# Mixture-of-experts rows: weighted on leaving PSUM and scattered with addition into two DRAM sums

## The diff under test

The weights of the four choices are computed before the moves for the first eight tiles, and two parts per step for the others. Each moved row takes its weight along beside its destination, now a row of the sums (`row_0` is 32 times the partition, in place of `pair_0`). ScalarE's copy out of PSUM multiplies by that weight. The scatter becomes an indirect DMA that adds into one of two sums of 4224 rows in DRAM, in turns, and waits for the scatter before it into the same sum. The sums are first zeroed by two DMAs. Empty slots are added, as zeros, to rows behind the tokens. The end loads two sums, and adds them in groups of mostly four tiles.

```diff
--- before.py
+++ after.py
...
@@ -60,6 +58,7 @@
 LATER = [(a, a + PART) for a in range(FIXED, SLOT_TILES, PART)]
 assert LATER[-1][1] == SLOT_TILES
 WEIGHT_PARTS = 2 * TOPK + 2
+PARTS_PER_STEP = 2
 SHARED_FIRST = 4
 PLAN = [("shared", t) for t in range(1, 1 + SHARED_FIRST)]
 for _t in range(1 + SHARED_FIRST, TT):
@@ -102,7 +101,10 @@
 
 MOVES = 3
 RING = MOVES * TOPK
-ROW = D + 1
+ROW = D + 2
+SUMS = 2
+SUM_ROWS = TOKENS + P
+SUM_GROUPS = [(a, min(a + 4, TT)) for a in range(1, TT - 4, 4)] + [(29, 31), (31, 32)]
 BLANKS = 26
 OUTS = 8
 EIDS = 4
@@ -160,6 +162,7 @@
         sdn_w = sb("sdn_w", [P, 2, D])
         x_sb = sb("x_sb", [P, TT, D])
         slots_dram = nc.dram_tensor("slots_dram", (SLOT_TILES * P, ROW), F32).ap()
+        sums_dram = [nc.dram_tensor(f"sums_dram{i}", (SUM_ROWS, D), F32).ap() for i in range(SUMS)]
         xn = sb("xn", [P, 4, D])
         row_sb = sb("row_sb", [P, ROW_LEN])
         col_sb = sb("col_sb", [P, 4])
...
@@ -195,8 +198,7 @@
         sel = piece(1)
         hot_b = piece(2, 2).bitcast(BF16).rearrange("p (k t e) -> p k t e", k=TOPK, e=E)
 
-        load4 = gu_w[:, 0:2 * LOADS].rearrange("p (s e) c i -> p s (e c i)", s=LOADS
-                                               ).rearrange("p s (k d) -> p s k d", k=TOPK)
+        sums = gu_w[:, :].rearrange("p e c i -> p (e c i)").rearrange("p (m t d) -> p m t d", m=SUMS, d=D)
         small = sb("small", [P, 7, TT * GROUPS])
         idxf = sb("idxf", [P, TT, TOPK])
         e_row = sb("e_row", [P, 8, E])
...
@@ -331,7 +334,7 @@
         x_rest = x[:, ROWS:CTX, :].rearrange("b (q j) d -> q b (j d)", j=REST)
         out_rest = out[:, ROWS:CTX, :].rearrange("b (q j) d -> q b (j d)", j=REST)
         slot_tiles = slots_dram.rearrange("(u p) d -> p u d", p=P)
-        pair_tiles = pairs_dram.rearrange("(p t k) d -> p t (k d)", t=TT, k=TOPK)
+        sum_tiles = [m[0:TOKENS, :].rearrange("(p t) d -> p t d", t=TT) for m in sums_dram]
         tile_order = list(range(1, TT)) + [0]
 
         block = ctx.enter_context(nc.Block())
@@ -350,7 +353,7 @@
 
             sp.dma_start(sgu_w[:, :, :, :], sh_gate_up).then_inc(shared_w_in, 16)
             sp.dma_start(sdn_w[:, :, :], sh_down).then_inc(shared_w_in, 16)
-            sp.wait_ge(blank_made, 2)
+            sp.wait_ge(blank_made, 3)
             for u in range(0, SLOT_TILES, BLANKS):
                 sp.dma_start(slot_tiles[:, u:u + BLANKS, :],
                              blank[:, :].unsqueeze(1).to_broadcast([P, BLANKS, ROW])).then_inc(blanked, 16)
@@ -361,6 +364,9 @@
             for m in range(4):
                 e = slice(8 * m, 8 * m + 8)
                 sp.dma_start(dn_w[:, e], down[:, e]).then_inc(expert_w_in, 16)
+            for m in sums_dram:
+                sp.dma_start(m.rearrange("(p t) d -> p t d", p=P),
+                             blank[:, 0:D].unsqueeze(1).to_broadcast([P, SUM_ROWS // P, D])).then_inc(zeroed, 16)
 
             def load_tile(u):
 
@@ -391,24 +397,14 @@
             used_parts(sp, slots, part)
             sp.wait_ge(parts_scattered, 1)
 
-            def store(a, b):
-
+            for g, (a, b) in enumerate(SUM_GROUPS):
+                for m in range(SUMS):
+                    sp.dma_start(sums[:, m, a:b, :], sum_tiles[m][:, a:b, :]).then_inc(sums_in[g], 16)
+            for g, (a, b) in enumerate(SUM_GROUPS):
+                sp.wait_ge(tile_summed, g + 1)
                 sp.dma_start(out_rest[:, :, (a - 1) * D:(b - 1) * D],
                              x_sb[:, a:b, :].rearrange("p j d -> p (j d)")).then_inc(stored, 16)
-
-            for n in range(TT - 1):
-                if n >= LOADS:
-                    sp.wait_ge(tile_summed, n - LOADS + 1)
-                sp.dma_start(load4[:, n % LOADS].rearrange("p k d -> p (k d)"), pair_tiles[:, n + 1, :]
-                             ).then_inc(pairs_in[n % LOADS], 16)
-                for a, b in OUT_GROUPS:
-                    if b - 1 == n - LOADS + 1:
-                        store(a, b)
-            for a, b in OUT_GROUPS:
-                if b - 1 > TT - 1 - LOADS:
-                    sp.wait_ge(tile_summed, b - 1)
-                    store(a, b)
-            sp.wait_ge(stored, 16 * (1 + len(OUT_GROUPS)))
+            sp.wait_ge(stored, 16 * (1 + len(SUM_GROUPS)))
 
 
         @block.gpsimd
@@ -446,7 +442,8 @@
                 const(pool.affine_select(mask[:, :], mask[:, :], [[width, n]], ALU.is_ge, 0.0, base=width - 1,
                                          channel_multiplier=-1))
             pool.memset(blank[:, 0:D], 0.0).then_inc(blank_made, 1)
-            pool.iota(blank[:, D:ROW].bitcast(I32), [[0, 1]], base=PAIRS, channel_multiplier=0).then_inc(blank_made, 1)
+            pool.iota(blank[:, D:D + 1].bitcast(I32), [[0, 1]], base=TOKENS, channel_multiplier=1).then_inc(blank_made, 1)
+            pool.memset(blank[:, D + 1:ROW], 0.0).then_inc(blank_made, 1)
             inverse_root(ROOTS[0])
             const(pool.memset(batch_mask[:, :, :], 0.0))
             for g in range(4):
...
@@ -489,7 +486,7 @@
             pool.wait_ge(slots_ready, 1)
             pool.wait_ge(blanked, 16 * (SLOT_TILES // BLANKS))
             for n in range(TT - 1):
-                pool.wait_ge(ids_set, n + 1)
+                pool.wait_ge(ids_set, 2 * n + 2)
                 for k in range(TOPK):
                     r = n % MOVES * TOPK + k
                     pool.wait_ge(staged, n * TOPK + k + 1)
@@ -498,13 +495,17 @@
                                             out_offset=bass.IndirectOffsetOnAxis(ap=slot_i[:, at:at + 1], axis=0),
                                             in_=xg[:, r, 0:ROW], in_offset=None).then_inc(moved[r], 16)
 
+            pool.wait_ge(zeroed, 16 * SUMS)
+
             def scatter(u):
                 pool.wait_ge(y_ready, u + 1)
-                pool.indirect_dma_start(out=pairs_dram,
+                if u >= SUMS:
+                    pool.wait_ge(scattered[(u - SUMS) % OUTS], 16 * ((u - SUMS) // OUTS + 1))
+                pool.indirect_dma_start(out=sums_dram[u % SUMS],
                                         out_offset=bass.IndirectOffsetOnAxis(
-                                            ap=xg[:, u % RING, D:ROW].bitcast(I32), axis=0),
-                                        in_=yb[u % OUTS], in_offset=None, bounds_check=PAIRS - 1,
-                                        oob_is_err=False).then_inc(scattered[u % OUTS], 16)
+                                            ap=xg[:, u % RING, D:D + 1].bitcast(I32), axis=0),
+                                        in_=yb[u % OUTS], in_offset=None,
+                                        compute_op=ALU.add).then_inc(scattered[u % OUTS], 16)
 
             for u in range(FIXED):
                 scatter(u)
@@ -631,7 +632,8 @@
                 if kind == "expert":
                     act.wait_ge(y_done, s + 1)
                     wait_if(act, scattered[u % OUTS], 16 * (u // OUTS))
-                    act.activation(yb[u % OUTS], y_ps(s), ACT.Copy).then_inc(y_ready, 1)
+                    act.activation(yb[u % OUTS], y_ps(s), ACT.Copy, scale=xg[:, u % RING, D + 1:ROW]
+                                   ).then_inc(y_ready, 1)
 
             def steps_of(a, end):
 
@@ -1264,14 +1266,39 @@
             seq(dve.tensor_copy(slot_i[:, TOPK:], slot_f[:, 1:, :].rearrange("p t k -> p (t k)")))
             dve.sem_inc(slots_ready, 1)
 
+            sum4 = small[:, 6, 0:TT]
+            hot_score = cnt.rearrange("p (t e) -> p t e", e=E)
+
+            def weights(part):
+                g, part = divmod(part, WEIGHT_PARTS)
+                a, b = GROUPS_OF_TILES[g]
+                k, reduce = divmod(part, 2)
+                if k < TOPK and not reduce:
+                    seq(dve.tensor_tensor(hot_score[:, a:b], hot_b[:, k, a:b], sc3[:, a:b], ALU.mult))
+                elif k < TOPK:
+                    seq(dve.tensor_reduce(wts[:, a:b, k:k + 1], hot_score[:, a:b], AX.X, ALU.add))
+                elif not reduce:
+                    seq(dve.tensor_reduce(sum4[:, a:b], wts[:, a:b, :], AX.X, ALU.add))
+                    seq(dve.tensor_scalar(sum4[:, a:b], sum4[:, a:b], 1e-20, None, ALU.add))
+                else:
+                    seq(dve.reciprocal(sum4[:, a:b], sum4[:, a:b]))
+                    seq(dve.tensor_scalar(sum4[:, a:b], sum4[:, a:b], ROUTE_SCALE, None, ALU.mult))
+                    seq(dve.tensor_tensor(wts[:, a:b, :], wts[:, a:b, :],
+                                          sum4[:, a:b].unsqueeze(2).to_broadcast([P, b - a, TOPK]), ALU.mult))
+
+            for part in range(WEIGHT_PARTS):
+                weights(part)
+
             def set_ids(n):
 
                 r = n % MOVES * TOPK
                 if n >= MOVES:
                     for k in range(TOPK):
                         dve.wait_ge(moved[r + k], 16 * (n // MOVES))
-                ids = xg[:, r:r + TOPK, D:ROW].rearrange("p r a -> p (r a)").bitcast(I32)
```

(42 more changed lines are left out.)

## What the kernel has to compute

```python
x = x + attention(_layernorm(x), ...)      # touches the first 16 positions; the others get the bias ob
...
def _L0_ffn_ref(hidden_states, ...):        # called with _layernorm(x)
    topk_idx, topk_w = _route(tokens, router_weight, router_bias)   # TOP_K = 4, weights scaled to sum 2.5
    gate_vals = jax.nn.silu(jnp.einsum('th,eih->tei', tokens, gate_w))
    up_vals = jnp.einsum('th,eih->tei', tokens, up_w)
    expert_out = jnp.einsum('tei,ehi->teh', gate_vals * up_vals, down_w)
    sel = jnp.take_along_axis(expert_out, topk_idx[:, :, None], axis=1)
    mixed = (sel * topk_w[:, :, None]).sum(1)
    ...
    return mixed + shared
x = x + ffn(_layernorm(x), ...)
```

## Baseline

| what | value |
|---|---|
| time, median of 3 runs | 595.94 us (595.82 to 596.26) |
| profiled execution: time, span | 594.66 us, 592.9 us |
| busy: PE, DVE, ACT, POOL | 448.8, 291.9, 255.5, 291.4 us |
| granted TensorE clock, mean | 0.86; 1.00 from 165 to 530 us |
| 317 to 530 us, a scatter | POOL L503, 983 ns, x134 over the stage |
| 545 to 593 us | DVE busy 44.51 of 48 us, DMA share 0.91, 355 GB/s |
| one addition of the end | DVE L1384, 128x256 f32, 480 ns, x124 |
| a product and a reduction over 31 tiles of 32 (routing) | DVE L1259 1.74 us, L1263 1.20 us |
| fastest slices: loads at 103 to 133 us, the end | 375 and 417 GB/s; 409 GB/s |
| DMA in HBM, whole execution | 53.01 MB read, 58.60 MB written |

### Its profile

How to read it: one execution, slowest core, us unless ns; L and a number is a source line. 1 busy time by engine, 2 the same in 40 slices (tenths; PEclk the granted TensorE clock), 3 DMA queues, 4 the chain that set the end, 5 groups by cost and what they waited for, 6 DMA issues and landing times.

```text
span 592.9 us, 9220 instructions
## 1 busy us (share of the span) xinstructions
PE 448.8 (76%) x2264; PEld 339.0 (57%) x2264; DVE 291.9 (49%) x948; ACT 255.5 (43%) x705; POOL 291.4 (49%) x304
## 2 busy tenths in 40 slices
PE   0498654471898999999999999999999999970000
PEld 0397533320365656555678888888888888850000
DVE  3987377868584333333343332222222333225997
ACT  0177511103565555555425555555555555540000
POOL 4442110104777777777733566666655555660000
PEclk9969555565799999999999999999999999995555
DMA  8999999992223233223343555554455554528996
GB/s 232 254 271 260 264 273 251 375 417 102 99 98 106 100 108 108 102 104 108 107 141 106 163 157 162 153 165 145 149 148 159 168 162 149 172 80 316 409 409 239
DMA packets 60134, 110.97 MB, mean 187 GB/s; under 512 B 7977, under 2 KB 45356, under 8 KB 58160
## 3 DMA queue, kind: packets, MB, share of 16 engines
q1 hardware_dynamic: 47264, 76.67, 43.3%
q0 software_dynamic: 12384, 32.59, 15.7%
q10 hardware_dynamic: 432, 1.08, 0.5%
HBM read 53.01 MB, written 58.60 MB: 188 GB/s over the span
## 4 chain that ended last, share of the span: by engine, by line
PE 55%; DVE 20%; DMA 8%; ACT 7%; POOL 6%; issue 4%; SPq 0%; POOLq 0%; ACTq 0%; DVEq 0%
PE two_banks L847 28%; PE two_banks L884 10%; DVE x_sb L1384 8%; DMA slots_dram<-loopb,slot_i 6%; PE two_banks L825 5%; ACT loopb L603 4%; POOL slots_dram L497 3%; PE two_banks L854 3%; PE two_banks L679 2%; DVE stats L966 1%; PE two_banks L879 1%; PE two_banks L758 1%; PE two_banks L794 1%; PE two_banks L672 1%; DMA x_sb<-in_x 1%
## 5 line engine op out<-in xcount | busy, mean ns | idle before, releaser
L503 POOL DMA_INDIRECT pairs_dram<-routing,loopb x134 | 131.7, 983 | 97.7 <-issue 79.2
L497 POOL DMA_INDIRECT slots_dram<-loopb,slot_i x124 | 121.0, 976 | 44.4 <-issue 28.6
L847 PE MATMUL two_banks<-gu_w,loopb 128*128 x536 | 137.9, 380 | 0.0
L1332 DVE TENSOR_TENSOR loopb<-loopb,two_banks 128x128 f32<-128x128 f32 x134 | 38.5, 288 | 152.0 <-ACT loopb L626 152.0
L847 PEld LDWEIGHTS two_banks<-gu_w,loopb 128*128 128x128 f32 x536 | 91.5, 190 | 7.0
L617 ACT ACTIVATE loopb<-two_banks 128x256 f32<-128x256 f32 x165 | 62.5, 379 | 65.7 <-PE two_banks L825 65.7
L884 PE MATMUL two_banks<-dn_w,loopb 128*128 x268 | 80.1, 381 | 0.0
L603 ACT ACTIVATE loopb<-x_sb,shift,rstd 128x256 f32<-128x256 f32 x124 | 66.4, 591 | 18.7 <-DVEq L1265 12.4
L847 PE MATMUL two_banks<-sgu_w,loopb 128*128 128x512 f32 x124 | 64.2, 642 | 10.7 <-ACT loopb L617 10.4
L825 PE MATMUL two_banks<-ident,loopb 128*128 128x128 f32 x330 | 63.8, 276 | 2.2 <-ACT loopb L603 1.7
L626 ACT ACTIVATE loopb<-two_banks 128x128 f32<-128x128 f32 x166 | 45.7, 275 | 36.5 <-PE two_banks L847 36.3
(11 more groups left out here) (193 smaller groups left out, 519.6 us busy)
## 6 DMA issues: line engine op xcount, KB each, us to landing
slots_dram<-blank SPq DMA_DIRECT2D x6, 3341.0 KB, 36.5
loopb<-slots_dram SPq DMA_DIRECT2D x134, 128.5 KB, 2.2
gu_w<-pairs_dram SPq DMA_DIRECT2D x31, 512.0 KB, 6.5
gu_w<-in_gate_up SPq DMA_DIRECT2D x4, 2048.0 KB, 24.3
dn_w<-in_down SPq DMA_DIRECT2D x4, 1024.0 KB, 12.3
x_sb<-in_x SPq DMA_DIRECT2D x3, 1024.0 KB, 14.6
out<-x_sb SPq DMA_DIRECT2D x3, 1024.0 KB
pairs_dram<-routing,loopb POOLq DMA_INDIRECT x134, 2.5
```

Of the source, the lines that this page charges most:

```text
L497: pool.indirect_dma_start(out=slots_dram, out_offset=bass.IndirectOffsetOnAxis(ap=slot_i[:, at:at + 1], axis=0), in_=xg[:, r, 0:ROW], in_o ...
L503: pool.indirect_dma_start(out=pairs_dram, out_offset=bass.IndirectOffsetOnAxis(ap=xg[:, u % RING, D:ROW].bitcast(I32), axis=0), in_=yb[u % ...
L847: ins = pe.matmul(o, rows[:, c, :], w, start=(c == 0), stop=(c == KC - 1))
```

## Timing with the edit

Change in run time: +15.0%.

The kernel takes 684.25 us (681.11 to 686.26 over 10 runs) against 595.52 us before; the ratio is 1.1504, with a 95% interval of 1.1474 to 1.1533. The profiled execution has a span of 684.2 us, against 592.9 us before.

What follows compares the result with a forecast made beforehand. The prediction took the scatters' wait into the same sum to pace the expert stage at 1.85 us per tile, over TensorE's 1.63. Sum: 596 - 24 (end) + 5 (early) + 30 (stage) = 607 us; predicted 606 us, range 574 to 655.

Steps and rivals of the forecast that it cites:

- the length of a round: Expert stage: scatters into the same sum take 3.7 us for two tiles, 1.85 us per tile, adding 30 us.
- the plain scatter's own time to landing: Expert stage, scatter's wait: a plain scatter lands 2.5 us after its issue.
- The addition: Expert stage, adding scatter: also reading its destination from DRAM adds an estimated 0.9 us, between bounds of nothing and 2.2 us.
- The restart: Expert stage, GpSimd: it restarts 0.3 us after the landing of the scatter it waits for.
- a plain scatter's round of 2.8 us would fit in two tiles: Expert stage: landing after 2.5 us plus restart of 0.3 us fits in two tiles, 3.26 us.
- with a cheap addition the kernel would take 577 us: Expert stage: addition costs the DMA under 0.45 us, scatters stay hidden behind TensorE, about 577 us; chance of faster 0.42.
- TensorE would wait for output buffers in the whole stage: Expert stage: with scatters at 1.85 us per tile, TensorE waits for output buffers throughout.
- The end falls from 61 to 37 us: Kernel's end: two rows per token instead of four make it some 37 us instead of 61, -24 us.
- the two terms: Kernel's end: VectorE's 62 tile additions, about 30 us, and DMA transfers of sums and output, about 30 us at 409 GB/s.
- The early stage costs 5 us: Before the expert stage: weight parts ahead of the first ids, about 4 us, and zeroing, together put at +5 us.
- Direction: Whole kernel: chances of faster 0.42, same 0.04, slower 0.54.
- The upper bound for a round: Expert stage: a round of 5.0 us for two tiles would make 2.5 us per tile and +117 us.

## Afterwards

### Why the kernel became slower, and the stage by nearly four times what was forecast

The main cause is a chain on GpSimd. In each of the two sums, a scatter may be issued only when the last one into it has landed, and with the addition such a round takes 4.89 us for two tiles, 2.446 us per tile, where TensorE needs 1.62. Over 133 intervals that is 110 us, and the end gives back 23. With the addition left out and the wait kept, the kernel took 601.5 us instead of 684.25; with the wait left out and the addition kept, 607.9 us. Taken apart on the chip, with an end of 36 to 38 us from the last scatter's start, and 48 us with three sums (the rows without a wait scatter into eight areas in turn, of which the end reads two; these two and the one with three sums are single runs):

| scatter | us per tile | over 133 intervals against 1.613 | kernel, us |
|---|---|---|---|
| writes, no wait | 1.613 | 0 | 572.8 |
| writes, waits for the one two tiles before | 1.820 | +27.5 | 601.5 |
| adds, no wait | 1.863 | +33.2 | 607.9 |
| adds, waits for the one two tiles before (the change) | 2.446 | +110.8 | 684.25 |
| adds, waits for the one three tiles before (three sums) | 1.881 | +35.7 | 618.6 |

Neither part makes the loss alone: 27.5 and 33.2 us add up to 61, and together they cost 111. Without the wait only GpSimd's issue counts, 1.56 + 0.30 us; the longer flight is hidden. With the wait, issue, flight and restart stand in series, and every part that the addition lengthens is paid.

**The step that failed: the length of a round.** The prediction put it at 3.7 us for two tiles and so the stage at +30 us. Its parts against the measured ones, per round of one sum:

| part | predicted | changed kernel | same wait, plain writes |
|---|---|---|---|
| issue's start to landing | 2.5 + 0.9 | 3.98 (1.56 issue, 2.42 after) | 2.70 (0.96 issue, 1.74 after) |
| landing to the start of the next issue, at least | 0.3 | 0.73 | 0.74 |
| the rest, mostly behind the other sum's issue | 0 | 0.18 | 0.20 |
| round, twice the us per tile | 3.7 | 4.89 | 3.64 |

The landings are means (for the plain writes, of the 33 of 134 that the trace lets one assign). Every term was too small. One miss is the plain scatter's own time to landing, forecast with the median of 2.5 us where the mean is 2.70. The other three:

- The addition was estimated at 0.9 us and costs 1.28, and nearly half of it, 0.60 us, is GpSimd's own: the longer issue. The prediction asked what the DMA has to read, and left GpSimd's issue at its old length. The other 0.68 us come after it. That is close to the 0.72 us by which the packets of one scatter grew on each DMA engine; that the one is the cause of the other is not shown. The pages' lines for GpSimd's queue (packets, MB, share of 16 engines' span), first for the kernel with the same wait and plain writes, then for the changed kernel:

```profile
q0 software_dynamic: 12384, 33.96, 15.8%
```

```profile
q0 software_dynamic: 25248, 33.96, 28.3%
```

  The bytes are the same, and the packets are 12864 more, 96 for each of 134 scatters. In the stage's packets, a plain scatter goes in 32 packets of 4096 bytes, an adding one in 128 of 1024 bytes, a row each; the packets of one scatter keep each of the 16 engines busy for 0.35 us against 1.07 us.
- The restart was read from a row in which GpSimd waited for nothing: 0.30 us is the distance of two issues back to back. In the changed kernel no scatter began under 0.73 us after the landing that it waits for. The trace of before had nearly this distance as well, in another wait. ScalarE's copy and the scatter that waits for it:

```profile
422.73 0.38 ACT L634 ACTIVATE routing<-two_banks 128x256 f32<-128x256 f32 x1
...
423.88 0.98 POOL L503 DMA_INDIRECT pairs_dram<-routing,loopb  x1 [0.65 <-issue]
```

  The copy ends at 423.11, and the scatter begins 0.77 us later, as 107 of the 134 do. Not every wait costs that much. In the kernel with neither addition nor wait for a landing, 112 of 134 scatters began 0.27 to 0.28 us after the end of their copy:

```profile
403.06 0.47 ACT L633 ACTIVATE routing<-two_banks,loopb 128x256 f32<-128x256 f32 x1
...
403.80 0.96 POOL L503 DMA_INDIRECT area<-routing,loopb  x1 [0.67 <-ACT routing L633]
```

  The traces differ in where the wait stands. Here the scatter's own instruction carries it; before, and for the landings in the changed kernel, it stands in an instruction ahead of the scatter, and the issue began 0.69 to 0.71 us after that instruction had ended. No run moved the wait from one place to the other with all else equal. If the landing's wait cost 0.28 us, a round would be some 0.45 us shorter, about 4.4 us by this estimate, still far over two tiles.
- Two chains on one engine in program order hold each other up; most of the 0.18 us of a round that remain are that. In 41 of 132 rounds of the changed kernel the next scatter began right behind the other sum's issue, 0.30 us after its end, and these hold 19.6 of the 23.3 us left over in all.

The Trainium skill, "DMA: Bandwidth & Descriptors", section "Anatomy of one DMA — SWDGE (gpsimd) path", fits a DMA from GpSimd by 2.0 us and bytes over 436e3, which gives an estimate of 2.3 us for these 128 KB; plain scatters come near it with 2.70 us, adding ones took 3.98 us, and for them the measurement decides. The same section has a semaphore wait served on the issuing sequencer before dispatch, and the trace agrees: no scatter of the changed kernel was issued under 0.73 us after the landing it waits for.

**That a plain scatter's round of 2.8 us would fit in two tiles, and that with a cheap addition the kernel would take 577 us.** This was the way named for a faster kernel, and as the kernel is written it was closed from the start. With no addition at all, the round took 3.64 us, over the 3.23 us of two tiles without the wait, and the kernel 601.5 us, still 1.4% over the kernel before. With a restart of 0.28 us in place of 0.74 it would be 3.2 us by an estimate, just within two tiles; no run tried that. Only plain writes without the wait reach 572.8 us.

**That TensorE would wait for output buffers in the whole stage.** It waited for input tiles, 67.7 us of the 70.5 ahead of its transposes, because the ring's places come free with the landings; ScalarE's copies waited for an output buffer for 1.6 us in all. The limit behind both is the same, the pace of the scatters.

**The end falls from 61 to 37 us.** Right in size. From the last scatter's start it went from 61.3 to 38.1 us. Of the two terms, VectorE's was put at 30 us for 62 tile additions and measured 19.2: an addition over four tiles takes 1.22 us, where one weighted tile took 0.48. The 34 us after the last landing run at a DMA share of 0.92 and 359 GB/s, so it is the transfers that set this end.

**The early stage costs 5 us.** Right in size: the first scatter starts 4.3 us later. VectorE's weight parts for the first eight tiles take from 143.87 to 148.60 us, ahead of the first ids, and the first move starts at 150.24 us instead of 144.60. About 1 us of this delay is there already before the weight parts begin; whether the zeroing causes it was not tested.

**Direction.** Slower was the likelier side in the forecast, and it was, but the 684 us lie outside the range of 574 to 655 us. The upper bound for a round, 5.0 us with +117 us for the stage, was nearly met with 4.89. By the forecast's own sum it gives 694 us, but the range ended at 655: it was priced and then left out.

**How the profile hides it.** GpSimd's largest idle time before the scatters is put down to ScalarE's copy out of PSUM, 62.7 us, and to DMAs 45.1 us. Apart from the 13.5 us ahead of the first scatter, the 62.7 us name the wrong engine. A line of ScalarE's timeline in the changed kernel, and three of GpSimd's:

```profile
391.38 0.47 ACT L635 ACTIVATE routing<-two_banks,loopb 128x256 f32<-128x256 f32 x1
...
398.59 1.56 POOL L504 DMA_INDIRECT sums_dram<-routing,loopb  x1 [1.18 <-DMA sums_dram<-routing,loopb]
400.49 1.55 POOL L504 DMA_INDIRECT sums_dram<-routing,loopb  x1 [0.34 <-issue]
403.64 1.56 POOL L504 DMA_INDIRECT sums_dram<-routing,loopb  x1 [1.60 <-ACT routing L635]
```

The third scatter's rows had left PSUM with this copy at 391.85 us, 12 us before. What it waited for is the first one's landing at 402.91 us, and 0.73 us after that it began. The copy named beside it is that of a tile further on; its end releases nothing for this scatter. From the fifth scatter on, each one began over 4.5 us after its own copy had ended.

### What to carry to other kernels

When results are added into DRAM, the additions into the same place form a chain; price a round as issue, flight and restart, each read from a row in which the engine really waited, and compare it with the pace of the stage times the number of sums. Look also where the wait stands, ahead of the scatter or in its own instruction (0.73 and 0.28 us here). Here 4.9 us a round and 1.62 us per tile ask for three sums at least, and then GpSimd's 1.86 us to issue an adding scatter is the floor; with three sums the kernel took 618.6 us, still more than the 594.9 us of the kernel before. The kernel with neither addition nor wait took 572.8 us, 22 us less than before; against 27.5 us of wait or 33.2 us of addition, either part alone uses up that gain. The Trainium skill, "DMA: Bandwidth & Descriptors", section "Rules for kernel authors", asks to wait for the earlier DMA's semaphore wherever an accumulating DMA meets another access of the same bytes; that the wait can't simply be dropped rests on this, and no run here tried it.

### What the runs showed of the hardware

- An adding scatter of 128 rows of 1 KB occupies GpSimd for 1.56 us, a plain one for 0.96 to 0.98 us, and it goes in 128 packets of 1024 bytes instead of 32 of 4096.
- From a landing to the start of the issue that waits for it GpSimd took at least 0.73 us, with the wait in an instruction ahead of the scatter; from the end of ScalarE's copy to the issue it took 0.77 us in the kernel before, where the wait stands like that, and 0.28 us where the scatter's instruction carries the wait. Between two issues without a wait it takes 0.30 us.
- The adding scatters landed 3.98 us after their issue's start when chained, and 4.14 us after it (mean of the 84 that can be assigned) when issued every 1.86 us: denser issue slowed them by 0.16 us.
